# Half a chunk of scores for four images at once, in four PSUM banks, in a windowed-attention block

## The diff under test

A call `score(c, t)` now makes the scores of four windows of all four images: 16 matmuls (x32 instructions) into four banks, `S_PS[0]` to `S_PS[3]`. There are two calls a chunk, and units are counted by `unit_of(c, t, g) = 8c + 4t + g`. Everything else has four banks: `T_PS` is moved to banks 4 and 5, `X_PS` (6) takes the centred input and k, `Y_PS` (7) takes the second attention half, `project`, `center2` and the second variance. Two score banks are lent out between calls: `S_PS[0]` to the first variance, v and q, `S_PS[1]` to the first attention half. The number of instructions is unchanged except for TensorE's waits. The waits change with the banks, and so does the hand-written order on TensorE, ScalarE, VectorE and GpSimd.

```
-        S_PS = [ps[:, 0, :], ps[:, 1, :]]
-        T_PS = [ps[:, 2, :], ps[:, 3, :]]
-        FA, FB = ps[:, 4, :], ps[:, 5, :]
-        O_PS, D_PS = ps[:, 6, :], ps[:, 7, :]
-        OD_PS = [O_PS, D_PS]
+        S_PS = [ps[:, g, :] for g in range(G)]
+        T_PS = [ps[:, 4, :], ps[:, 5, :]]
+        X_PS, Y_PS = ps[:, 6, :], ps[:, 7, :]
+        OD_PS = [S_PS[1], Y_PS]
...
-            def score(c, r):
-                if r == 0:
+            def score(c, t):
+                if t == 0:
                     pe.wait_ge(q_copied, c + 1)
                     pe.wait_ge(k_masked, c + 1)
                     if c >= 1:
                         pe.wait_ge(k_scaled, c)
-                n = unit(c, r, 0)
-                if n >= 2:
+                        pe.wait_ge(divided, 2 * (c - 1) + 1)
+                    else:
+                        pe.wait_ge(v_copied, 1)
+                elif there(c + 1):
+                    pe.wait_ge(log1, c + 2)
+                n = unit_of(c, t, 0)
+                if n:
                     pe.wait_ge(biased, n)
                 for pr in range(2):
                     for ab in range(2):
-                        w = 4 * (r // 2) + 2 * pr + ab
-                        for u in range(2):
-                            g = 2 * (r % 2) + u
-                            ins = pe.matmul(S_PS[u][NT * ab:NT * (ab + 1), 256 * pr:256 * (pr + 1)],
+                        w = 4 * t + 2 * pr + ab
+                        for g in range(G):
+                            ins = pe.matmul(S_PS[g][NT * ab:NT * (ab + 1), 256 * pr:256 * (pr + 1)],
...
             def wait_q(f):
-                pe.wait_ge(k_copied, f + 1)
                 if f >= 1:
-                    pe.wait_ge(k_scaled, f)
+                    pe.wait_ge(v_copied, f + 1)
...
             def make_v(f):
+                if f >= 1:
+                    pe.wait_ge(biased, unit_of(f - 1, 1, 0) + 1)
+                else:
+                    pe.wait_ge(log1, 1)
...
             def attend(c, t):
                 pe.wait_ge(expd, 8 * c + 4 * t + 4)
                 pe.wait_ge(v_copied, c + 1)
-                if c == 0:
+                if t == 0:
+                    pe.wait_ge(biased, unit_of(c, 1, 1) + 1)
+                elif c == 0:
                     pe.wait_ge(late_ready, 1)
-                elif t == 0:
-                    pe.wait_ge(x1_ready, c)
                 else:
-                    pe.wait_ge(kept2, c)
+                    pe.wait_ge(log2, c)
```

More of the change, by code:

```diff
@@ L220, in _ @@
                 f = c + 1
[L221 to L226, removed]
+                if there(c):
+                    for g in range(G):
+                        subtract_max(c, 0, g)
+                if there(c - 2):
+                    norm2(c - 2)
+                if there(c):
+                    subtract_max(c, 1, 0)
                 if f >= 1 and there(f):
@@ L229, in _ @@
                 if there(c):
-                    subtract_max(c, 3, 0)
-                    subtract_max(c, 3, 1)
+                    for g in range(1, G):
+                        subtract_max(c, 1, g)
         @block.scalar
@@ L359, in _ @@
                     inv_std1(f)
+                if there(p - 1):
+                    inv_std2(p - 1)
                 if there(p):
                     inv_den(p, 1)
+                if p == NCH - 1:
+                    act.preload_act_table_set("gelu_and_others")
+                    gelu(0)
+                    act.preload_act_table_set("natural_log_exp_and_others")
                 if there(c):
                     exp_round(c, 0)
+                    exp_round(c, 1)
                 if there(f):
@@ L523, in _ @@
                 if there(c):
-                    add_bias(c, 0, 0)
-                    find_max(c, 0, 0)
-                    add_bias(c, 0, 1)
-                    find_max(c, 0, 1)
-                if there(p):
-                    divide(p, 0)
-                if there(c):
-                    add_bias(c, 1, 0)
-                    find_max(c, 1, 0)
-                    add_bias(c, 1, 1)
-                    find_max(c, 1, 1)
+                    for g in range(G):
+                        add_bias(c, 0, g)
+                        find_max(c, 0, g)
                 if there(f):
@@ L539, in _ @@
                 if there(c):
-                    add_bias(c, 2, 0)
-                    find_max(c, 2, 0)
+                    for g in range(2):
+                        add_bias(c, 1, g)
+                        find_max(c, 1, g)
                 if there(p):
@@ L544, in _ @@
                 if there(c):
-                    add_bias(c, 2, 1)
-                    find_max(c, 2, 1)
-                    add_bias(c, 3, 0)
-                    find_max(c, 3, 0)
+                    for g in range(2, G):
+                        add_bias(c, 1, g)
+                        find_max(c, 1, g)
+                    divide(c, 0)
                 if there(p):
                     keep2(p)
-                if there(c):
-                    add_bias(c, 3, 1)
-                    find_max(c, 3, 1)
                 if c == -1:
@@ L797, in _ @@
                     turn(p, 3)
-                if there(c):
-                    score(c, 1)
                 if there(f):
                     variance1(f)
+                if p == NCH - 1:
+                    up(0)
                 if there(p):
                     attend(p, 1)
-                if p == NCH - 1:
-                    up(0)
                 if there(c):
                     turn(c, 0)
-                    score(c, 2)
+                    score(c, 1)
+                    turn(c, 1)
                 if there(f):
@@ L819, in _ @@
                 if there(c):
-                    turn(c, 1)
-                    score(c, 3)
+                    attend(c, 0)
                 if there(f):
```

120 lines of the change are left out of this document (56 added, 64 removed).

## The computation

```
h = ln(xw) * g1 + b1;  q, k, v = split(h @ qkv_w.T + qkv_b), 4 heads of 8
attn = softmax(q k^T * 8**-0.5 + bias[head])      # 64 x 64 for each window and head
xw = xw + (attn @ v) @ proj_w.T + proj_b
h = gelu(ln(xw) @ fc1_w.T + fc1_b)                # 128 hidden channels
out = xw + h @ fc2_w.T + fc2_b
```

## Baseline

| | us |
|---|---|
| median of three runs (188.22 to 192.5) | 189.28 |
| the profiled execution | 188.29 |
| its span, which the trace's times count from | 186.6 |
| TensorE busy | 169.2 |
| ScalarE busy | 129.2 |
| VectorE busy | 120.2 |
| GpSimd busy | 91.4 |

### One profiled run, no edit

One profiled execution on the slowest core, in us unless ns is written; L12 is line 12 of the kernel. 1 busy time (PEld: TensorE's weight loads), 2 busy tenths in 40 slices (PEclk: granted clock), 3 DMA queues, 4 the chain that ended last, 5 costly groups with the idle time before them and its releaser, 6 DMA issues.

```text
span 186.6 us, 6349 instructions
## 1 busy us (share of the span) xinstructions
PE 169.2 (91%) x2688; PEld 92.4 (50%) x2688; DVE 120.2 (64%) x220; ACT 129.2 (69%) x180; POOL 91.4 (49%) x103
## 2 busy tenths in 40 slices
PE   7976999999999999999999999999999878738882
PEld 7642465566456546565565565455655533102210
DVE  3486965978687677869786977677697821403222
ACT  4546595569677866868696779677843385798881
POOL 7402674647492856567484937584766540020000
PEclk9999999999999999999999999999999999999999
DMA  2840000000000000000000000000000000001323
GB/s 71 231 174 4 0 2 4 4 4 2 4 4 0 4 4 2 4 5 0 4 4 4 0 4 5 0 4 0 4 5 4 0 4 0 29 27 56 116 112 112
DMA packets 3245, 4.71 MB, mean 25 GB/s; under 512 B 946, under 2 KB 1298, under 8 KB 3218
## 3 DMA queue, kind: packets, MB, share of 16 engines
q1 hardware_dynamic: 2840, 4.23, 6.7%
q0 software_dynamic: 256, 0.07, 0.4%
q10 hardware_dynamic: 122, 0.01, 0.0%
HBM read 2.21 MB, written 2.10 MB: 23 GB/s over the span
## 4 chain that ended last, share of the span: by engine, by line
PE 67%; DVE 10%; ACT 10%; issue 5%; DMA 3%; POOL 3%; ACTq 1%; DVEq 0%; POOLq 0%
PE ps L670 17%; PE ps L686 12%; PE ps L605 9%; PE ps L704 9%; PE ps L711 7%; DVE s_sb L477 7%; ACT hid L342 5%; PE ps L651 4%; PE ps L751 4%; PE ps L629 3%; DMA raw_b<-in_L_conv_rpb_dram 3%; POOL raw_b L193 2%; DVE mx L487 1%; ACT rstd L330 1%; ACT pt L255 1%
## 5 line engine op out<-in xcount | busy, mean ns | idle before, releaser
L211 POOL TENSOR_TENSOR s_sb<-s_sb,mx 128x512 f32<-128x512 f32 x64 | 66.6, 1045 | 61.1 <-DVE mx L487 61.1
L477 DVE TENSOR_TENSOR s_sb<-ps,bias_t 128x512 f32<-128x512 f32 x64 | 43.9, 686 | 26.0 <-PE ps L670 25.0
L487 DVE TENSOR_REDUCE mx<-s_sb 128x8 f32<-128x512 f32 x64 | 43.9, 686 | 2.2
L670 PE MATMUL ps<-k_m,q_sb 32*64 32x256 f32 x512 | 35.0, 387 | 2.9 <-DVE s_sb L477 2.1
L686 PEld LDWEIGHTS ps<-ident,s_sb 128*128 128x128 f32 x256 | 27.5, 140 | 17.7 <-issue 10.3
L255 ACT ACTIVATE pt<-ps 128x1024 f32<-128x1024 f32 x32 | 32.5, 1016 | 5.1 <-PE ps L686 4.2
L686 PE MATMUL ps<-ident,s_sb 128*128 128x128 f32 x256 | 34.9, 279 | 0.0
L670 PEld LDWEIGHTS ps<-k_m,q_sb 32*64 32x64 f32 x512 | 16.4, 131 | 15.2 <-DVE s_sb L477 5.6
L704 PEld LDWEIGHTS ps<-pt,v_blk 128*32 128x32 f32 x1024 | 15.0, 110 | 8.1 <-ACT pt L255 6.0
L704 PE MATMUL ps<-pt,v_blk 128*32 128x64 f32 x1024 | 17.6, 220 | 1.5 <-ACT pt L255 1.5
L342 ACT ACTIVATE hid<-ps,fb 128x1024 f32<-128x1024 f32 x16 | 17.0, 1110 | 2.0 <-PE ps L751 2.0
(11 more groups left out here) (92 smaller groups left out, 190.5 us busy)
## 6 DMA issues: line engine op xcount, KB each, us to landing
x_sb<-in_x_dram SPq DMA_DIRECT2D x8, 256.0 KB, 4.8
out_dram<-y_sb SPq DMA_DIRECT2D x7, 256.0 KB, 2.0
out_dram<-y_sb SPq DMA_DIRECT2D x2, 128.0 KB, 1.8
raw_b<-in_L_conv_rpb_dram POOLq DMA_DIRECT2D x8, 8.0 KB, 2.7
f_nat<-in_L_conv_fc_w_dram SPq DMA_DIRECT2D x2, 16.0 KB
w_nat<-in_L_conv_qkv_w_dram ACTq DMA_DIRECT2D x1, 12.0 KB
p_nat<-in_L_conv_proj_w_dram SPq DMA_DIRECT2D x1, 4.0 KB
vec_r<-in_L_conv_ln_g_dram ACTq DMA_DIRECT2D x1, 0.1 KB
```

Source lines behind the costliest of these rows:

```text
L211: pool.tensor_tensor(tile, tile, mx[:, n % 4, :].unsqueeze(2).to_broadcast([128, 2 * NH, NT]), ALU.subtract).then_inc(shifted, 1)
L477: dve.tensor_tensor(s_sb[:, n % NSB, :, :, :].rearrange("p a h m -> p a (h m)"), S_PS[u].rearrange("p (a k) -> p a k", a=2), bias_t[:, :, ...
L487: dve.reduce_max(mx[:, n % 4, :], s_sb[:, n % NSB, :, :, :].rearrange("p a h m -> p (a h) m"), AX.X)\
L670: ins = pe.matmul(S_PS[u][NT * ab:NT * (ab + 1), 256 * pr:256 * (pr + 1)], q_sb[C * g:C * (g + 1), c % 2, NT * w:NT * (w + 1)], k_m[C * g: ...
```

## On the chip

Faster: a run takes 4.7% less time than it did.

The changed kernel takes 180.16 us, the median of four runs (179.46 to 181.38), against 189.7 for the kernel before, run beside it (four runs, 188.22 to 192.5). The ratio is 0.953, with a 95% interval from 0.944 to 0.962; it leaves out the run of 192.5, which fell in a slower state of the chip. The forecast was 180.1 with a range from 177.7 to 184.9. The profiled execution takes 179.46, span 177.7; before it was 188.29 and 186.6.

A forecast was written before the change was run, and what follows sets the result against it. A middle chunk was taken to be bound by TensorE's own work. From 188.29 us, -7.3 (six middle chunks), +0.4 (first scores), -1.0 (first chunk) and -0.3 (last chunk) gave 180.1 us, range 177.7 to 184.9.

The forecast's parts named there:

- The price of a call: TensorE's score step with 16 matmuls: 1.05 us, between bounds of 1.02 and 1.94, where a round of 8 takes 1.02.
- The three waits: New TensorE waits in a middle chunk, for exponential, `turn` and q pair: 0.93 us a chunk against 0.15 before.
- The exponential: First wait: the second half's `attend` on TensorE starts 0.31 us late, behind ScalarE's logarithm and exponential.
- The `turn`: Second wait: `turn(c, 1)` on TensorE starts 0.18 us late, since it writes banks that the exponential of `turn(c, 0)` reads.
- The pair with q: Third wait: q's pair writes the bank of v, so it starts 0.44 us late, after ScalarE's copy of v.
- The cover of the copy of q: Next chunk's scores wait for the copy of q; this is hidden with only 0.2 us to spare.
- The period: Middle chunk falls from 17.31 to 16.1 us: 15.16 of TensorE work plus 0.93 of waits; 7.3 us over six chunks.
- The first scores: At the start, scores wait for the copy of v, which lies in a score bank: 14.76 against 14.38, +0.4 us.
- A: Rival: eight tiles don't run side by side on TensorE, each call takes 1.94 us; 192.9 us, slower than before; chance 0.06.
- B: Rival: waits hanging on ScalarE's in-order queue come out twice as long, giving back 6.5 us; 186.6 us; chance 0.09.
- C: Rival: reading the banks becomes the bound, with VectorE operations 10% longer; 5.6 us go back, 185.7 us; chance 0.03.
- D: Rival: the waits vanish because ScalarE gets ahead; 173.6 us; chance 0.04.

The follow-up runs named there:

- Experiment 4: Changed kernel with each score call cut into two pairs of images, 8 matmuls at a time, another step between the halves: 194.35 us, ratio 1.025.
- experiments 2 and 3: Changed kernel with a score call's matmuls reordered, one whole image after the other, or one window position after the other: 180.94 us and 180.59 us.
- 5: Changed kernel with each exponential of two banks split into two instructions of one bank each: 177.91 us, ratio 0.939.
- 6: Changed kernel with the copy of v ahead of the second scaled copy of k on ScalarE: 178.35 us, ratio 0.943.
- experiment 7: Changed kernel with the root of the second norm back ahead of the exponential, directly behind its logarithm: 184.06 us, ratio 0.974.
- experiment 9: Changed kernel with the first chunk's v written into a transpose bank: 179.94 us, ratio 0.948.
- experiment 10: Changed kernel with exponentials of one bank each, v copied before k's second scaled copy, and first v in a transpose bank: 175.16 us, ratio 0.925.
- experiment 8: Changed kernel with the copies of k put back between the chunk's first two exponentials on ScalarE: 195.48 us, ratio 1.032.

## Review

### Why the prediction was right

The bound: the period was TensorE's own work, and it fell when that did. Held.

The price of a call, the step on which the sum rests: 1.05 forecast, 1.05 measured. The two properties read from single rows, four row groups at once and two column halves at once, do add up. Experiment 4 gives the same from the other side. The Trainium skill's 4 ns a tile (TensorE: Matmul & The Clock Gate, Measured speedup vs the span model) gave an estimate of 1.04, and the trace agrees within 0.01: four further tiles cost 0.03 us. The prediction put this down to more weight loads ahead of the first matmul. In the trace the first eight products of a call start 6.6 ns apart (77.799 to 77.845) and the first four of a round too (82.162 to 82.182), so the last of the eight starts 0.026 us later than the last of the four. The Trainium skill also says that matmuls keep the program's order in their starts and their ends (the same page, The mechanism). The starts in the run image by image don't (experiments 2 and 3), and the measurement decides; the ends are modelled in the profile and tell nothing on it.

The work of a chunk: 15.16 forecast. The steps without their waits come to 15.92 - 0.87 = 15.05. The 0.1 is in one step: `turn` to variance was put at 1.02 and takes 0.93 (79.87 to 80.80). The prediction had used 0.92 only for two groups with equal tiles; both of these are 128 by 128, so its own reading fits here too and it wasn't applied.

The three waits: total 0.93 forecast, 0.87 measured, each counted as the start less the time at which the step before would have let it go. The exponential: 0.31 and 0.31 (82.17 - 80.80 - 1.06), and that they are equal is luck. It starts 3.29 us after the chunk's first scores, not 3.40, since the logarithm ahead of it was charged its length, 0.68, where the distance to the next start is 0.57; TensorE is free for the product 0.09 earlier too, by the step of 0.93; and the latency from exponential to product is 1.08 (1.06 forecast). The `turn`: 0.18 and 0.27 (86.41 - 85.09 - 1.05). Here the prediction took for a `turn` the 1.06 that an `attend` needs after its exponential's start, and it is 1.17 (85.24 to 86.41). The trace has a separate wait instruction of `turn` for the exponential (L684) on TensorE's sequencer, 86.31 to 86.36, behind the exponential's end at 86.27 and ahead of the first weight load at 86.38. Before `attend` none stands between the exponential's end (82.12) and the load at 82.17. That may be the 0.1; no run tests it. The pair with q: 0.44 and 0.29 (91.68 - 90.42 - 0.97). The release itself is 0.05 behind the copy's end, as forecast. The copy starts earlier: the queue's two scaled copies of k were charged their length, 1.44, but the next instruction starts 1.33 after them (89.11 to 90.44), as a start-to-start distance. So the near match of the total is in part luck: the second wait came out 0.09 longer and the third 0.15 shorter. Each name held in an experiment that takes that wait away (5, 6) or makes it longer (7, a bracket of 1.01 for 0.35).

The cover of the copy of q: 0.2 us forecast. At the last chunk's scores the copy ends at 124.64 + 0.69 = 125.33 and they start at 125.56, so 0.23.

The period: 16.1 forecast, 15.92 measured, 0.11 from the steps and 0.06 from the waits. Over six chunks, -7.3 forecast and 6 x (15.91 - 17.31) = -8.4 measured. This is the largest error, and of one sign.

The first scores: +0.4 forecast, 15.37 - 14.38 = +0.99 measured. From the k pair to the scores the distance grew by 4.40 - 3.93 = 0.47, which is the wait foreseen. The other 0.52 lies ahead of it: the first centring pair takes 5.36 to 6.78, 1.42 us, and the k pair starts at 10.97, against 10.45 before, 10.76 in experiment 9 and 10.14 in experiment 10. It isn't the change's. The run image by image has the changed kernel's program up to there, and its k pair starts at 10.10 and its first scores at 14.50. So this part differs from one execution to the next; what sets it isn't shown.

The first chunk: -1.0 forecast, 14.71 - 15.85 = -1.14 measured. The last chunk with the closing part: -0.3 forecast, and (177.7 - 125.56) - (186.6 - 134.10) = -0.36 measured. The sum of the measured terms is -8.4 + 1.0 - 1.1 - 0.4 = -8.9, and 188.29 - 8.83 = 179.46. The forecast sum was -8.2: the period's error of 1.1 and the start's of 0.6 partly cancel, and 0.5 of the latter is that execution's start. Like for like, the forecast is 0.6 above the measured 179.46; that the median, 180.16, lies so near it is chance.

The rivals. A fell by the call's 1.05, and experiment 4 shows what it would have been. B fell by 0.87 for 0.93; it was nearer than it looks: experiment 7, with one ScalarE instruction moved, comes to 184.06, more than half of the way from the forecast to B's 186.6, and experiment 8 goes beyond it. C: VectorE's durations are those of before and 13.16 of 15.92 us are used, so the rule cited with it from the Trainium skill (TensorEngine Tiling (Array Packing), PSUM Bottleneck) doesn't bind here, where one kind of step got twice as fast and not all of them four times. D fell, but experiment 10 shows that two of the three waits can be made to go.

### What to carry to other kernels

Where products of a quarter of the array's rows and half its columns are queued, count what a step costs from start to start, and ask whether more independent tiles fit in it: here twice the products took 1.05 us for 1.02. The banks this needs come from somewhere, and the new order has waits; list each with who releases it, count what stands ahead of the releaser on its engine, and charge that queue by distances between starts. An instruction ahead of a critical one on an in-order engine can cost its whole issue distance each period (here 0.67 us for a root), and splitting a long one at the bank's border lets the reader's hold go early.

### What the runs showed of the hardware that was not expected

The order of 16 products within a call hardly matters: 1.05 to 1.09 us in four orders, though in one of them four products for the same row group stand in a row, and their starts don't keep the program's order.

`turn` is followed 0.93 us later by the variance, which has its tile shape (128 by 128), and 1.02 us later by the scores, which have another. That the shape makes the 0.09 fits these rows, and no run tests it.

Splitting an exponential of 1024 columns into two of 512 costs ScalarE 0.06 us (1.08 for 1.02 from first start to last end), far below what it frees.

An idle stretch of 1.94 us on TensorE was followed, in two of the chunks that have it, by products at half the rate and a granted clock of 0.91, which cost 1.6 us beyond the wait itself. Shorter waits, up to 1.01 us, were not followed by it in any middle chunk of the profiled runs. The closing part has idle stretches of up to 2.85 us, and there the mean granted clock (140 to 173 us) was 1.00 in the changed kernel's profile and 0.90 to 0.95 in those of all experiments but 4, whose closing part lies later and has a clock of 0.50 from 173 to 176 us. The times of one kernel go with it: the changed kernel's four runs took 179.46, 179.8, 180.51 and 181.38 us at mean clocks of 0.998, 0.990, 0.985 and 0.981.
